# Input products for four steps at a time, more filler columns and another order of the two chains in a skewed LSTM

### What does this kernel compute?

```python
skewed = zeros(b, c, h, 2*w - 1).at[:, :, rows[:, None], rows[:, None] + arange(w)].set(x)
i2s = einsum('oc,bchy->bohy', W2, skewed) + b2          # the input's part of the gates
xs = moveaxis(i2s[:, :, :, :w], 3, 0)                   # 256 steps
def step(carry, xt):
    pc, ph = carry
    s2s = W1_prev @ shift_down_one_row(ph) + W1_cur @ ph + b1
    g = xt + s2s
    o, f, i = sigmoid(g[0:bo]), sigmoid(g[bo:2*bo]), sigmoid(g[2*bo:3*bo])
    nc = f * pc + i * tanh(g[3*bo:4*bo])
    nh = o * tanh(nc)
    return (nc, nh), nh
```

### What was edited?

The input products of four steps are made at once (of two from step 120 on), in one product for each kind of gate or in two halves of the rows; each reads four neighbouring columns of each row and writes them four steps apart in PSUM. They are issued in pieces, between the hidden products of the four steps ahead of theirs. The products that nobody reads get other sizes and now follow each step up to 199. With two chains ScalarE's order is another, it copies the state only for the first chain, and VectorE writes both copies for the second. The rest of the input is loaded, and waited for, in four parts of rows. Before the LSTM there are six and a half such products of 512 columns in place of five.

```diff
...
 EARLY = 24
+EDGE = 120
 ALONE = 144
...
+THIRD = 160
...
-        through = vals[:, 1, 1]
-        spare = vals[:, 1, 0]
+        through = vals[:, 0, 1]
+        spare = vals[:, 1, 1]
...
-        rest_loaded = sems("rest_loaded")
+        rest_loaded = [sem(f"rest_loaded{k}") for k in range(HALF // PART)]
...
+        def single(t):
+            j = t // BATCH if t < EDGE else EDGE // BATCH + (t - EDGE) // 2
+            tau, n = t % (BATCH if t < EDGE else 2), rows(t)
+            return [sums[:, j % 2, k, tau * n:(tau + 1) * n] for k in range(2)]
...
-            for half in range(2):
-                for k in range(HALF // PART):
-                    load(sp, half, PART * k, PART * (k + 1), CW, W, rest_loaded[half])
+            for k in range(HALF // PART):
+                for half in range(2):
+                    load(sp, half, PART * k, PART * (k + 1), CW, W, rest_loaded[k])
...
+            def ahead(n):
+                calls = -(-n // WARM)
+                for _ in range(calls):
+                    warm(n // calls)
             pe.wait_ge(cleared, 1)
-            for _ in range(5):
+            for _ in range(6):
                 warm(WARM)
             pe.wait_ge(wx_ready, 1)
             for k in range(2):
                 ins = nc.tensor.matmul(through[:, k:k + 1], tile(wx[0], k), st[:, 0:1], start=True, stop=True)
             ins.then_inc(mean_through, 1)
+            warm(WARM // 2)
             pe.wait_ge(ready, 1)
-            def input_sums(c, t, r0, r1):
-                used = LOW if t < EARLY else slice(0, P)
+            def loads(t):
                 if t == 0:
                     pe.wait_ge(first_loaded, 16 * NB)
                 if t == EARLY:
                     for half in range(2):
                         pe.wait_ge(block_loaded[half], 16 * NB)
-                if t == CW:
-                    for half in range(2):
-                        pe.wait_ge(rest_loaded[half], N_REST)
+                if t >= CW and (t - CW) % PART == 0 and (t - CW) // PART < HALF // PART:
+                    pe.wait_ge(rest_loaded[(t - CW) // PART], N_REST)
+            def input_piece(to, t, steps, k, r0, a, b):
+                half = a // HALF
+                used = LOW if t < EARLY else slice(0, P)
+                x0 = (a - HALF * half) * (WX - 1) + PAD + t - HALF * half
+                x = img[used, x0:x0 + (b - a) * (WX - 1)].rearrange("p (r w) -> p r w", w=WX - 1)[:, :, 0:steps]
+                nc.tensor.matmul(to.rearrange("p s r -> p r s")[:, a - r0:b - r0], tile(wx[half], k)[used], x, start=a == r0, stop=True, skip_group_check=True)
+            starts = [*range(0, EDGE, BATCH), *range(EDGE, ALONE, 2)]
+            def pieces(j):
+                t = starts[j]
+                n, steps = rows(t), BATCH if t < EDGE else 2
+                cut = [(0, HALF), (HALF, n)] if n > HALF else [(0, n)] if n <= HALF // 2 else [(0, n // 2), (n // 2, n)]
+                each = [[(k, a, b) for a, b in cut] for k in range(2)]
+                if len(cut) == 2 and steps == BATCH:
+                    each = [[(k, a, b)] for k in range(2) for a, b in cut]
+                return t, n, steps, each
+            def issue(j, turn):
+                t, n, steps, each = pieces(j)
+                if turn == 0:
+                    loads(t)
+                    for k in range(2):
+                        if j >= 2:
+                            pe.wait_ge(gates_ready[k][0], starts[j - 1])
+                for k, a, b in each[turn]:
+                    to = sums[:, j % 2, k, 0:steps * n].rearrange("p (s r) -> p s r", s=steps)
+                    input_piece(to, t, steps, k, 0, a, b)
+            def input_sums(c, t, r0, r1):
+                loads(t)
                 for k in range(2):
...
+                    pe.wait_ge(gates_ready[k][c if t > ALONE else 0], done(c if t > ALONE else 0, t - 1))
+                    to = sums[:, c, k, 0:r1 - r0].rearrange("p (s r) -> p s r", s=1)
+                    input_piece(to, t, 1, k, r0, r0, r1)
+            def hidden_sums(to, c, t, r0, r1):
                 if t <= ALONE:
                     if t:
                         pe.wait_ge(hid_ready, t)
@@ -1173,15 +1212,35 @@
                     if c == 1:
                         pe.wait_ge(high_ready[1], t - ALONE)
                 for k in range(2):
-                    nc.tensor.matmul(sums[:, c, k, 0:r1 - r0], tile(wh, k), hid[:, (t - 1) % RING, r0:r1],
-                                     start=False, stop=True).then_inc(sums_ready[k][c], 1)
-
-            for t in range(STEPS):
+                    nc.tensor.matmul(to[k], tile(wh, k), hid[:, (t - 1) % RING, r0:r1],
+                                     start=False, stop=True, skip_group_check=True).then_inc(sums_ready[k][c], 1)
+            for turn in range(len(pieces(0)[3])):
+                issue(0, turn)
+            for j, t0 in enumerate(starts):
+                _, n, steps, _ = pieces(j)
+                each = pieces(j + 1)[3] if j + 1 < len(starts) else []
+                for tau in range(steps):
+                    t = t0 + tau
+                    hidden_sums(single(t), 0, t, 0, n)
+                    gap = steps // len(each) if each else 0
+                    busy = gap and tau % gap == 0
+                    if busy:
+                        issue(j + 1, tau // gap)
+                    if n <= 40:
+                        ahead(640 if busy else 768)
+                    elif n <= HALF // 2:
+                        ahead(512 if busy else 832)
+                    else:
+                        ahead(544 if n <= 96 else 480)
+            for t in range(ALONE, STEPS):
                 for c, r0, r1 in chains(t):
                     input_sums(c, t, r0, r1)
-                    hidden_sums(c, t, r0, r1)
-                if t + 1 < ALONE:
-                    warm(WARM if rows(t) <= HALF else WARM // 2)
+                    hidden_sums([sums[:, c, k, 0:r1 - r0] for k in range(2)], c, t, r0, r1)
+                if t < ALONE + 32:
+                    ahead(192)
+                elif t < ALONE + 56:
+                    ahead(128)
...
-            def gates(c, t, r0, r1):
+            def first_gates(of, c, t, r0, r1):
                 act.wait_ge(sums_ready[0][c], done(c, t))
-                nc.scalar.activation(vals[:, c, 0, 0:r1 - r0], sums[:, c, 0, 0:r1 - r0], ACT.Tanh,
-                                     bias=bias[:, 0:1]).then_inc(gates_ready[0][c], 1)
+                nc.scalar.activation(vals[:, c, 0, 0:r1 - r0], of, ACT.Tanh, bias=bias[:, 0:1]).then_inc(gates_ready[0][c], 1)
+            def last_gates(of, c, t, r0, r1):
                 act.wait_ge(sums_ready[1][c], done(c, t))
-                nc.scalar.activation(gate1[:, r0:r1], sums[:, c, 1, 0:r1 - r0], ACT.Tanh,
-                                     bias=bias[:, 1:2]).then_inc(gates_ready[1][c], 1)
+                nc.scalar.activation(gate1[:, r0:r1], of, ACT.Tanh, bias=bias[:, 1:2]).then_inc(gates_ready[1][c], 1)
             def tanh_of_cell(c, t, r0, r1):
                 act.wait_ge(cell_ready[c], done(c, t))
...
+                nc.scalar.activation(vals[LOW, c, 0, 2 * THIRD:2 * THIRD + r1 - r0], cell[:, r0:r1], ACT.Tanh, scale=0.5).then_inc(tanh_ready[c], 1)
+            def shifted(t):
+                h = hid[:, t % RING]
+                act.wait_ge(low_ready, t + 1 - ALONE)
+                nc.scalar.copy(h[HIGH, 1:HALF + 1], h[LOW, 0:HALF]).then_inc(high_ready[0], 1)
             for t in range(ALONE):
-                gates(0, t, 0, rows(t))
+                first_gates(single(t)[0], 0, t, 0, rows(t))
+                last_gates(single(t)[1], 0, t, 0, rows(t))
                 tanh_of_cell(0, t, 0, rows(t))
             for t in range(ALONE, STEPS):
-                gates(0, t, 0, HALF)
+                n = rows(t) - HALF
                 if t > ALONE:
-                    shifted(1, t - 1, HALF, rows(t - 1))
+                    tanh_of_cell(1, t - 1, HALF, rows(t - 1))
+                first_gates(sums[:, 0, 0, 0:HALF], 0, t, 0, HALF)
+                last_gates(sums[:, 0, 1, 0:HALF], 0, t, 0, HALF)
+                first_gates(sums[:, 1, 0, 0:n], 1, t, HALF, rows(t))
                 tanh_of_cell(0, t, 0, HALF)
-                gates(1, t, HALF, rows(t))
-                shifted(0, t, 0, HALF)
-                tanh_of_cell(1, t, HALF, rows(t))
-            shifted(1, STEPS - 1, HALF, H)
+                last_gates(sums[:, 1, 1, 0:n], 1, t, HALF, rows(t))
+                shifted(t)
+            tanh_of_cell(1, STEPS - 1, HALF, H)
...
+            def old_part(c, t, r0, r1):
+                dve.wait_ge(gates_ready[0][c], done(c, t))
+                v.scalar_tensor_tensor(out=fc(c, r0, r1), in0=vals[LOW, c, 0, 0:r1 - r0], scalar=1.0, in1=cell[:, r0:r1],
+                                       op0=ALU.add, op1=ALU.mult)
+            def new_part(c, t, r0, r1):
+                dve.wait_ge(gates_ready[1][c], done(c, t))
```

(71 more changed lines are left out.)

### Where does the old version spend its time?

One profiled execution on the slowest core, in us unless ns is written; L12 is line 12 of the kernel. 1 busy time (PEld: TensorE's weight loads), 2 busy tenths in 40 slices (PEclk: granted clock), 3 DMA queues, 4 the chain that ended last, 5 costly groups with the idle time before them and its releaser, 6 DMA issues.

```text
span 1524.7 us, 17276 instructions; the slowest of 8 cores (1499.7 to 1524.7 us)
## 1 busy us (share of the span) xinstructions
PE 1284.0 (84%) x5920; PEld 828.7 (54%) x5920; DVE 685.1 (45%) x2269; ACT 555.3 (36%) x1624; POOL 441.1 (29%) x412
## 2 busy tenths in 40 slices
PE   0596995743799999969999988888899999989993
PEld 0232332332544433345676655557799999977762
DVE  4345222364726542222223345555555555566662
ACT  0121221404442312211122233333366666677772
POOL 0121120003511111003433455444433333334442
PEclk9997998775989999965555599999955555599997
DMA  9697897969754458649921030301202001201204
GB/s 196 148 317 206 189 336 200 245 133 194 148 146 120 114 142 201 155 78 194 183 32 24 1 55 1 56 1 23 34 1 43 13 1 17 39 1 26 31 0 56
DMA packets 267097, 156.39 MB, mean 103 GB/s; under 512 B 158752, under 2 KB 258656, under 8 KB 266976
## 3 DMA queue, kind: packets, MB, share of 16 engines
q1 hardware_dynamic: 210240, 86.05, 29.1%
q10 hardware_dynamic: 46400, 35.14, 8.8%
q0 software_dynamic: 10368, 34.09, 8.3%
HBM read 70.56 MB, written 50.59 MB: 79 GB/s over the span
## 4 chain that ended last, share of the span: by engine, by line
PE 34%; DVE 10%; ACT 9%; issue 2%; POOL 0%; DMA 0%; SPq 0%; DVEq 0%; POOLq 0%
PE sums_ls L1176 15%; PE sums_ls L1163 11%; PE vals_ls L1129 7%; ACT vals_ls L1198 4%; DVE hid_ls L1283 3%; DVE ig_ls L1265 3%; DVE cell_ls L1268 3%; ACT vals_ls L1206 3%; ACT gate_ls L1201 2%; DVE vals_ls L1262 1%; ACT hid_ls L1211 0%; POOL chunk_ls L1321 0%; DMA st_ls<-stats 0%; DVE wx L1252 0%; DVE hid_ls L1287 0%
## 5 line engine op out<-in xcount | busy, mean ns | idle before, releaser
L1163 PEld LDWEIGHTS sums_ls<-img_ls,wx 128*128 128x128 f32 (+1 forms) x1568 | 327.3, 258 | 107.4 <-issue 84.1
L1163 PE MATMUL sums_ls<-img_ls,wx 128*128 128x128 f32 (+18 forms) x1568 | 377.6, 378 | 0.5 <-DVE bias L1256 0.3
L1176 PE MATMUL sums_ls<-hid_ls,wh 128*128 128x128 f32 (+18 forms) x1472 | 321.2, 353 | 46.4 <-DVE hid_ls L1283 25.5
L355 PE MATMUL cps_l<-xb_l,wf_l 128*64 128x512 f32 x744 | 336.0, 606 | 0.0
L1176 PEld LDWEIGHTS sums_ls<-hid_ls,wh 128*128 128x128 f32 x1472 | 265.9, 254 | 115.4 <-DVE hid_ls L1283 44.3
L1321 POOL TENSOR_SCALAR chunk_ls<-hid_ls 64x512 f32<-64x512 f32 (+15 forms) x98 | 135.7, 1385 | 493.0 <-ACT hid_ls L1211 243.2
L1198 ACT ACTIVATE vals_ls<-sums_ls,bias 128x128 f32<-128x128 f32 (+18 forms) x368 | 114.9, 312 | 266.0 <-PE sums_ls L1176 260.7
L1129 PE MATMUL vals_ls<-ones_ls,wh 128*128 128x512 f32 (+1 forms) x296 | 202.2, 776 | 7.3 <-POOL ones_ls L1305 7.3
L1262 DVE SCALAR_TENSOR_TENSOR vals_ls<-vals_ls,cell_ls 64x128 f32<-64x128 f32 (+18 forms) x368 | 93.5, 254 | 245.8 <-ACT vals_ls L1198 238.5
L503 ACT ACTIVATE oc_l<-cps_l,nb_l 128x512 f32<-128x512 f32 x128 | 87.7, 687 | 313.0 <-PE cps_l L355 243.7
L353 PE MATMUL cps_l<-xa,wf_l 128*64 128x512 f32 x384 | 180.3, 619 | 3.4 <-issue 2.9
(11 more groups left out here) (160 smaller groups left out, 884.2 us busy)
## 6 DMA issues: line engine op xcount, KB each, us to landing
x<-oc_l ACTq DMA_DIRECT2D x252, 128.0 KB, 3.0
xb_l<-xa POOLq DMA_DIRECT2D x64, 258.0 KB, 4.9
xb_l<-xa_l POOLq DMA_DIRECT2D x64, 258.0 KB, 3.8
out_dram<-chunk_ls SPq DMA_DIRECT2D x30, 512.0 KB, 9.4
img_ls<-x SPq DMA_DIRECT2D x16, 896.0 KB, 19.1
xa<-in_x_dram SPq DMA_DIRECT2D x32, 256.0 KB, 11.4
xa_l<-in_x_dram SPq DMA_DIRECT2D x32, 256.0 KB, 15.7
xa<-x SPq DMA_DIRECT2D x8, 1024.0 KB, 27.9
```

Source lines behind the costliest of these rows:

```text
L355: ins = nc.tensor.matmul(cps[2 * C:P, b], wf[u][:, dw], copy_b[:, :, dw:dw + W], **f)
L1163: nc.tensor.matmul(sums[:, c, k, a - r0:b - r0], tile(wx[half], k)[used], x, start=a == r0, stop=False)
L1176: nc.tensor.matmul(sums[:, c, k, 0:r1 - r0], tile(wh, k), hid[:, (t - 1) % RING, r0:r1], start=False, stop=True).then_inc(sums_ready[k][c], 1)
```

### What were the times without the change?

| | before |
|---|---|
| median of the timed runs | 1528.19 us |
| the profiled execution: own time, span of its slowest core | 1526.56 us, 1524.7 us |
| spans of the cores | 1499.7 to 1524.7 us |
| mean granted TensorE clock of the cores | 0.803 to 0.830 |
| TensorE busy (matmul) | 1284.0 us, 84% |
| VectorE, ScalarE, GpSimd busy | 685.1, 555.3, 441.1 us |
| 670 to 680 us: granted clock, PE busy | 0.50, 10.00 of 10 us |
| 840 to 860 us: granted clock, PE busy, ScalarE instructions | 0.50, 20.00 of 20 us, 18 |
| 860 to 880 us: granted clock | 0.72 |
| 1080 to 1100 us: granted clock, PE busy, ScalarE instructions | 1.00, 16.37 of 20 us, 21 |
| 1100 to 1120 us: granted clock | 0.58 |
| 1300 to 1320 us: granted clock, PE busy, ScalarE instructions | 0.50, 19.62 of 20 us, 42 |
| 1320 to 1340 us: granted clock | 0.62 |

### Faster or slower?

Faster: a run takes 8.8% less time than it did.

The kernel took 1392.38 us (median of 4 runs, 1389.91 to 1393.82) against 1526.76 us of the kernel before beside it: a ratio of 0.9122, 95% interval 0.9101 to 0.9143, 134.4 us less. It lies 10 us under the forecast of 1402 us and inside its range.

What follows compares the result with a forecast made beforehand. TensorE at half clock was taken to bound two LSTM stretches. Early steps -80 us and two-chain steps -51 us make -131, less 5 for the first steps: 1402 us, range 1375 to 1475 us.

Steps and rivals of the forecast that it cites:

- Half a clock is what made the early steps slow: First low stretch, about 670 to 866 us: 52 early steps go from 3.77 to 2.2 us, about -80 us.
- The steps until the clock is up: First LSTM steps, before full clock is reached: 5 us taken off the summed gain of 131 us.
- Batching alone gives little at full clock: Early steps: taking most small input products off TensorE gives little at full clock, where the round through four engines is the step.
- The larger filler and the longer warm-up are what holds the early clock: Early steps: 640 to 768 filler columns in place of 512, after a longer warm-up; full speed expected to hold.
- The late filler holds the clock after step 144: Steps 144 to 199: 192 or 128 filler columns in place of none; full speed expected to hold.
- The two-chain steps, 51 us less: 112 two-chain steps: about 396 us falls to 345 us, 3.08 us each, by full clock and an earlier first-chain state copy.
- Steps 52 to 143 unchanged: One-chain steps between the two low stretches: stay at 2.3 to 2.9 us each.
- The loads end at 760 us and hold nothing up: Input loads during the LSTM: end at 760 us, before step 48 needs GpSimd's results.
- The strongest way to slower: Both stretches lose the clock, filler paid at half speed: 1528 + 16 + 45 = 1589 us; slower by over 1% had 0.06.
- one stretch at half clock: Only one of the two low stretches holds full clock: about 1495 us.

### Why the prediction held, and where its reasons did not

The change took 134 us off because TensorE's granted clock, which on the slowest core was at 0.50 for 201 us from the start of the LSTM and for 232 us from step 144 on, is now at 1.00 nearly throughout, and because a new order of the two chains saves 0.3 us in each of the last 112 steps. The main cause is the clock of the early steps, which give 72 us; the two-chain steps give 54 us, 33.7 of them by the new order and the rest by the clock. For the early clock the batched input products, with the rest of the input loaded in four parts, are enough: with both, but the old filler up to step 143 and the old warm-up the kernel took 1395.57 us, 3 us over the whole change.

- **Half a clock is what made the early steps slow: right.** A step of 17 rows went from 3.82 to 2.10 us. The forecast was 80 us for the first 52 steps, they gave 72.2: they take 2.18 us on average as forecast (2.2), but took 3.57 before, where the sum had 3.77. That figure comes out if the 196 us at half clock are shared among 52 steps; they held 56. The steps until the clock is up cost the slowest core 2.8 us over a core that kept it, where the sum had 5. In the reading of the old step, 0.96, 2.06 and 0.96 us make more than its 3.82 us, since the products overlap; from start to start they are 0.87, 1.99 and 0.96 us.
- **Batching alone gives little at full clock: right.** A core of the kernel before that happened to be at full clock did steps 0 to 23 in 50.4 us against 48.9.
- **The larger filler and the longer warm-up are what holds the early clock: this step failed.** Longer warm-up alone gave 1528.50 us, no change. With the old filler put back up to step 143 the kernel took 1397.69 us, and steps 0 to 51 stayed at 111 to 115 us. What the forecast left out is that batching brings the clock back. With the old filler a core of the unbatched kernel that lost the clock stayed at 0.50 for 130 to 205 us, up to step 56; the batched one lost it for 3 to 17 us at a time. Filler without batching brings it back too, within 17 to 27 us of the first fall, but by a dearer way: TensorE then sets the pace at 2.37 us a step against 2.04, and with the old order of the chains and the one wait for the loads the kernel took 1457.55 us. The Trainium skill, "TensorE: Matmul & The Clock Gate", Part 1: The HAM clock gate, says "the default state is throttled, and activity releases the throttle"; the unbatched kernel agrees as far as more filler columns ended its low stretch sooner. But the profile's busy share did not tell which kernel would keep the clock: of two unbatched cores at 20.00 of 20 us busy the one with the old filler lost it and the one with the larger filler kept it, and the batched one kept it at 17.78. What sets them apart no run here isolates.
- **The late filler holds the clock after step 144: right, but for the core that sets the time.** Without it all cores fell for 177 to 201 us and the kernel took 1419.88 us, 27.5 us more. With it, one of eight cores of the profiled run still fell for 44 us, which cost the slowest core 12.5 us in steps 144 to 175. With the old filler ahead of step 144, 256 columns a step in place of 480, seven of eight did, for 31 to 51 us; so this part of the larger filler does count.
- **The two-chain steps, 51 us less: right in size (54.1), and both parts were there.** The new order is worth 33.7 us where both kernels hold the clock, and with no late filler at all the two-chain steps were still 33.5 us shorter; on a core that keeps the clock a step takes 2.96 us (328.9 / 111; the forecast had 3.08), and the fallen core gave 12.4 us of that back. The forecast's 396 us for the old steps counts 61 + 53 = 114 of them where there are 112; they measured 395.4 us from the start of the first to that of the last, so its step times were some 2% low.
- **Steps 52 to 143 unchanged: nearly.** They gave 4.6 us, as the kernel before was still at half clock up to step 56.
- **The loads end at 760 us and hold nothing up, since step 48 is the first to need GpSimd's results: right for this kernel, but its reason looked at the wrong wait.** TensorE itself waits for the rest of the input at step 32. Where the wait is for all of it, a core of the kernel before that had kept full clock up to step 23 stood there for 16.5 us, and the unbatched kernel with the larger filler for 6.1 to 20.7 us. The kernel after issues the input products of step 32 at 726 us and does not stop, as it waits for a quarter of the rest at a time. With the one wait it would stand until about 763 us, when the loads had landed in those two, some 37 us; that is an estimate from these times, and no run tried it.
- **The strongest way to slower, the clock falling in both stretches with the filler paid at half speed, 1589 us:** it did not come. Where the larger filler was in and the clock fell all the same, it was back within 44 us. About 1495 us was the forecast for one stretch at half clock; with the late filler taken out and the late stretch lost on every core the kernel took 1419.88 us, as no filler was then paid for and the new order kept its 33.5 us.

Reading four neighbouring columns of a row at a time is no part of the gain. Turned round, the input products of 256 columns took 629 ns instead of 447, and the kernel took 1385.06 us, 7 us less, with no core losing its clock about step 144. The Trainium skill, "SBUF — State Buffer", Door 1: The DMA port swizzle, states 16-byte lines in SBUF, four fp32 words, where each access that crosses to a new line pays a penalty; the 447 and 629 ns agree. On PSUM it says that any non-contiguous pattern significantly slows matmuls; here the product with strided writes and neighbouring reads is the faster one, and the measurement decides. As reads and writes changed together, neither penalty is measured by itself.

### What carries over to other kernels?

A product off the path is not free of consequences. With the old filler the many small input products left this kernel at half clock for its first 56 steps; with batching, and loads in four parts, steps 0 to 51 took about 70 us less, though at full clock batching was worth 1.5 us in 24 steps. Before crediting filler, put the old amount back: here the filler and warm-up up to step 143 earned 3 to 5 us, which is within the intervals of the times, and the late filler 27. When steps get faster, look for the next coarse wait on a load; and read every core's clock, since the slowest one sets the time.

### What did the runs show of the hardware?

- The busy share does not tell whether the clock holds. With TensorE busy for 20.00 of 20 us a core of the kernel before (99 matmul instructions) fell to 0.50 after some 50 us, with no idle time before it; one with the larger filler (105 instructions) stayed at 1.00 until it stood for a load; with batched products and 17.78 of 20 us busy (72 instructions) a core stayed at 1.00.
- In the kernel before the clock came back in step 56, the first with 65 rows, on all eight cores, whether they had lost it at the first step or at step 23.
- The same input products, made 41% longer by another order of reads and writes, cost no time. TensorE was then busy for 37.33 of 40 us rather than 32.19, and no core lost its clock at the hand-over to the two chains; no mean clock was under 0.936, where otherwise one to five cores of each run had 0.933 or less. That the longer products are the cause is inferred from these runs; nothing else in the program differed.
- The fall after step 144 came on every core in steps 144 to 146 when the filler ended there, and the clock came back between steps 195 and 200, when the steps had grown; in the kernel before it came back between steps 201 and 205.
